# Ring sizes of 3, 3 and 4 for 4, 2 and 3, with newly ordered instruction lists, in a four-layer graph attention kernel

## Chip, cores and metric

The kernel runs on one core of one Trainium2 chip. The metric is the device time of one launch in microseconds (us). Before the change the median of three runs is 4340.65 us, with 4338.19 as the lowest and 4344.62 as the highest.

## What is computed

32 graphs of 512 nodes with 256 features share one adjacency matrix. Four layers follow each other, each with a residual sum and a layer norm. Layer 0 of the reference is two attention passes of its own, one without and one with the mask, between two dense layers. The kernel calls these two passes 0 and 1, and the three layers behind them 2, 3 and 4.

```python
def _layernorm(x, axis=-1, eps=1e-5):
    m = jnp.mean(x, axis=axis, keepdims=True)
    v = jnp.var(x, axis=axis, keepdims=True)
    return (x - m) / jnp.sqrt(v + eps)
...
# one layer with heads (here with 4; passes 0 and 1 have one head, layer 2 has 8)
e = e_src[:, :, None, :] + e_dst[:, None, :, :]
e = jnp.where(e >= 0, e, ALPHA * e)
e = jnp.where(mask, e, NEG_INF)
attn = jax.nn.softmax(e, axis=2)
h_prime = jnp.einsum('bijh,bjhd->bihd', attn, q)
return jax.nn.elu(h_prime.reshape(B, N, H * D))
...
x = _layernorm(x + _L0_gnn_ref(...), axis=-1)
x = _layernorm(x + _L1_gnn_ref(...), axis=-1)
x = _layernorm(x + _L2_gnn_ref(...), axis=-1)
x = _layernorm(x + _L3_gnn_ref(...), axis=-1)
```

## The kernel before

**Work and rounds.** The kernel is a software pipeline over the 32 graphs. The table `SCHEDULE` holds one list of steps for each engine. An engine works its list off once in a round, strictly in order. A word such as `~~heads.2.4.0` names a step and its place (layer 2, head 4, half 0); each `~` puts the step one round behind, so that in one round the engines work on up to four graphs. `whole_iteration` (L442) writes the list out four times ahead of a loop, 28 times as the body of a hardware loop and three times behind it, and leaves out the steps of graphs that do not exist. So the lists alone set the order of work, and the place where a list is cut is the place where its engine jumps back.

**One layer.** `xT` transposes the nodes on TensorE, and ScalarE copies the result out. `h` is the projection, together with the two score columns of each head. `rows` turns the source scores into rows; ScalarE copies them out (L1012), and SyncE writes them to DRAM (`fw`, L538) and then reads one row for each head back, spread over 128 partitions (`f1`, L546), into a ring of buffers `f1_rows`. VectorE takes a maximum (`rows`), TensorE spreads it (`score`), and ScalarE makes the exponents (`exps`). VectorE then forms `products` and `rest1` (L834, L841), which split the values into three bf16 parts, and GpSimd forms the third part (`rest2`, L597).

**Heads.** For each head ScalarE's `step` (L1060, four instructions) writes a 0/1 matrix into a buffer `tm`, as soon as its row is there and its buffer is free. VectorE's `T` (L848) takes the minimum with the mask. For layers 3 and 4 `N` (L854) writes the rest of the mask into a buffer `nm`. TensorE then multiplies by each (`heads` and `heads_n`, L1207, 32 matmuls in half 0 and 16 in half 1), and VectorE's `combine` reads the results. Layer 2 has no `N` and uses four products `all_v` (L1235) in its place; its first `combine` waits for all four.

**Rings.** The users of `tm`, `nm` and `f1_rows` take the slots in turn, in the order of the lists:

```python
def ring(users, n):
    slot = {job: k % n for k, job in enumerate(users)}
```

A round has 16 users of `tm`, 8 of `nm` and 18 of `f1_rows`. A `tm` slot is free when the product of its last user is done, and for layers 3 and 4 its `N` too. The eight PSUM banks are given out in the same way, by the order of TensorE's list (`bank_of`); the `skip` words only shift this count.

**Passes 0 and 1** have one head. Their weights are made by VectorE (`wide_weights`, L734; `mask`, L739), and `wide_out.0` and `h.0` are the longest products. Pass 0 also has a denominator `den`: GpSimd adds up the four weight tiles in three additions (`pT_sum`, L608), TensorE multiplies by ones, and VectorE takes the reciprocal (L743). `mlp1` and `mlp2` are the dense layers, `load_x`, `load_res` and `store_y` are GpSimd's transfers, and `norm` is the layer norm's last step. Told from `xT.3` on, TensorE's round ends in `wide_out.0.3`, `oT`, `wout` and `mlp2`.

Of the kernel before, what the change touches and what calls it, by code (L numbers as in the profile page):

```python
# [30 lines left out]
TM_RING, NM_RING, F1_RING = 4, 2, 3  # L31
# [7 lines left out]
        ~~~heads_n.3.1.0 ~~~heads.3.0.1 ~~~heads.3.1.1 ~~~heads.3.2.0 ~~score.1 ~~~heads_n.3.1.1
        ~~~heads.3.2.1 ~~~heads_n.3.2.0 ~~~heads.3.3.0 ~skip.0 ~~~heads_n.3.2.1 ~~~heads_n.3.3.0  # L40
        ~~~heads.3.3.1 ~~~heads_n.3.3.1 ~mlp1.2 ~mlp1.3 ~skip.1 ~~wide_out.1.0 ~~wide_out.1.1 ~~wide_out.1.2
        ~~res.0 ~~wide_out.1.3 ~~res.1 ~~~xT.4 ~~~h.4.0 ~~~h.4.1 ~~~h.4.2 ~~~h.4.3 ~~~rows.4 ~h.0.0 ~~~score.4
        ~h.0.1 ~h.0.2 ~~xT.2 ~h.0.3 ~~h.2.0 ~~h.2.1 ~~h.2.2 ~~h.2.3 ~rows.0 ~skip.4 ~~rows.2 ~~~heads_n.4.0.0
        ~~~heads_n.4.0.1 ~~~heads.4.0.0 ~~score.2 ~~~heads_n.4.1.0 ~~~heads_n.4.2.0 ~~~heads.4.0.1
        ~~~heads.4.1.0 ~score.0 ~~~heads.4.1.1 ~~~heads.4.2.0 ~~~heads_n.4.1.1 ~~~heads.4.3.0 ~~~heads.4.2.1
        ~~~heads_n.4.2.1 ~~~heads.4.3.1 ~~~skip.3 ~~~heads_n.4.3.0 ~~~heads_n.4.3.1 ~~all_v.0 ~~all_v.1
        ~~all_v.2 ~~heads.2.0.0 ~~heads.2.0.1 ~~all_v.3 ~~heads.2.1.0 ~den ~~heads.2.2.0 ~~heads.2.1.1
# [1242 lines left out]
```

## Time and profile before

| what | us |
|---|---|
| median of three runs | 4340.65 |
| the profiled execution | 4348.97 |
| its span, first to last instruction | 4347.4 |
| TensorE busy | 3976.1 (91% of the span) |
| VectorE busy | 3716.2 (85%) |
| ScalarE busy | 2568.0 (59%) |
| GpSimd busy | 1011.0 (23%) |
| mean granted TensorE clock, share of full speed | 0.983 |

The busy times are sums over the whole span. The profiled execution is 1.6 us longer than its span and 8.3 us longer than the median of the three runs. TensorE's busy share is 0.9 or more in nearly all slices, with the first and the last as exceptions, where the pipeline fills and drains.

### The profile page before, as it was taken

To read this page: it belongs to the slowest core of one execution; us is meant where nothing else is said; L and a number is where in the kernel's file an instruction comes from. 1 tells how busy PE (TensorE), PEld (TensorE's weight loads), DVE (VectorE), ACT (ScalarE), POOL (GpSimd) and SP (SyncE) were. 2 spreads that over 40 slices of the span, in tenths; PEclk is the share of its full clock that TensorE was granted. 3 is DMA by queue.
4 is the path that set the end of the run, shared out by engine and by line. 5 is a ranking of instruction groups with operands and counts; after the bars stand their busy time and mean duration, and the time that the engine had idled before them with its cause. 6 is when DMAs were issued, how large, how long until landed. Compare 5 with 4: busy or idle time off the path is not lost.

```text
span 4347.4 us, 126452 instructions
## 1 busy us (share of the span) xinstructions
PE 3976.1 (91%) x48676; PEld 3041.4 (70%) x48676; DVE 3716.2 (85%) x7308; ACT 2568.0 (59%) x4935; POOL 1011.0 (23%) x716
## 2 busy tenths in 40 slices
...
GB/s 75 39 45 60 41 50 53 55 43 60 41 50 53 55 43 60 41 50 53 55 44 60 41 49 55 55 44 60 40 47 57 53 46 60 40 47 57 48 38 30
DMA packets 108343, 217.10 MB, mean 50 GB/s; under 512 B 17824, under 2 KB 19616, under 8 KB 107744
## 3 DMA queue, kind: packets, MB, share of 16 engines
...
q14 instruction: 159, 1.30, 0.1%
...
## 4 chain that ended last, share of the span: by engine, by line
PE 47%; DVE 18%; ACT 13%; issue 11%; DMA 8%; POOL 2%; DVEq 1%; SPq 0%; ACTq 0%; POOLq 0%
PE bank L1126 28%; PE bank L1207 12%; ACT tm L1060 7%; DMA f_rows<-f_dram 6%; DVE tm L848 3%; PE bank L1252 3%; PE bank L1118 2%; DVE regionA L734 2%; POOL hpA L608 2%; DMA f_dram<-rows 2%; PE bank L1163 1%; DVE nm L854 1%; DVE tC L920 1%; DVE bn L805 1%; ACT xTC L962 1%
## 5 line engine op out<-in xcount | busy, mean ns | idle before, releaser
L1060 ACT ACTIVATE tm<-f_rows,steep 128x512 bf16<-128x512 f32 x2048 | 1297.3, 711 | 142.1 <-DMA f_rows<-f_dram 77.4
L591 POOL TENSOR_TENSOR rstd<-ve,minus_half 128x4 f32<-128x4 f32 x128 | 130.9, 1023 | 2261.2 <-DVE ve L813 2261.2
L597 POOL TENSOR_TENSOR regionC<-regionC 128x520 bf16<-128x520 f32 x256 | 431.0, 1707 | 604.7 <-DVE regionC L841 604.7
L1207 PE MATMUL bank<-regionC,nm 128*128 128x65 bf16 x12288 | 455.3, 195 | 47.3 <-DVE nm L854 31.1
L1207 PE MATMUL bank<-regionC,tm 128*128 128x65 bf16 x12288 | 445.9, 194 | 40.9 <-DVE tm L848 40.6
L1207 PEld LDWEIGHTS bank<-regionB,tm 128*128 128x128 bf16 x12288 | 410.5, 97 | 92.8 <-issue 87.9
L1126 PE MATMUL bank<-regionA 128*128 128x512 f32 x1024 | 471.9, 604 | 1.3 <-DVE hpA L754 1.3
L1126 PE MATMUL bank<-wx,regionA 128*128 128x256 f32 (+1 forms) x2048 | 464.7, 382 | 5.0 <-DVE hpB L788 4.3
L1207 PEld LDWEIGHTS bank<-regionC,nm 128*128 128x128 bf16 x12288 | 417.5, 98 | 56.9 <-issue 39.6
L1207 PEld LDWEIGHTS bank<-regionC,tm 128*128 128x128 bf16 x12288 | 409.8, 97 | 54.4 <-issue 41.4
L1207 PE MATMUL bank<-regionB,tm 128*128 128x66 bf16 x12288 | 418.1, 194 | 12.2 <-DVE tm L848 12.1
L1126 PEld LDWEIGHTS bank<-wx,regionA 128*128 128x128 f32 x2048 | 381.8, 190 | 59.0 <-DVE hpB L788 4.6
L848 DVE TENSOR_TENSOR tm<-tm,maskT 128x2048 bf16<-128x2048 bf16 x256 | 357.5, 1396 | 36.1 <-ACT tm L1060 36.0
L854 DVE TENSOR_TENSOR nm<-maskT,tm 128x2048 bf16<-128x2048 bf16 x256 | 342.5, 1338 | 29.1 <-PE bank L1207 26.5
L848 DVE TENSOR_TENSOR tm<-tm,priorT 128x2048 bf16<-128x2048 bf16 x256 | 357.1, 1405 | 11.2 <-ACT tm L1060 11.2
L1126 PEld LDWEIGHTS bank<-regionA 128*128 128x128 f32 x1024 | 185.5, 191 | 188.9 <-issue 186.7
L1126 PE MATMUL bank<-xTA,w 128*128 128x512 f32 x512 | 238.1, 608 | 37.1 <-issue 35.8
L1046 ACT ACTIVATE vhC<-hpC 128x512 f32<-128x512 f32 x128 | 79.6, 622 | 321.3 <-DVE hpC L900 321.3
L1126 PE MATMUL bank<-hB,regionB 128*128 128x259 f32 x1024 | 254.2, 395 | 16.0 <-DVE regionB L739 16.0
L1126 PE MATMUL bank<-wx,xTC 128*128 128x264 f32 x1024 | 250.4, 398 | 19.7 <-ACT xTC L962 19.7
L597 POOL TENSOR_TENSOR regionB<-regionB 128x528 bf16<-128x528 f32 x128 | 198.9, 1582 | 230.1 <-DVE regionB L841 230.1
L1126 PEld LDWEIGHTS bank<-hB,regionB 128*128 128x128 f32 x1024 | 190.0, 193 | 78.3 <-DVE regionB L739 36.6
...
## 6 DMA issues: line engine op xcount, KB each, us to landing
...
f_dram<-rows SPq DMA_DIRECT2D x64, 2.0 KB
```

The lines of the kernel that those rows point to most:

```text
L591: gp.tensor_tensor(ly.rstd[:, :], ly.ve[:, :], minus_half[:, :], ALU.pow).then_inc(ly.rstd_ready.sem, 1)
L597: gp.tensor_tensor(flat(x2, t), flat(x1, t), upper(x1, t), ALU.subtract).then_inc(L[l].rest2_ready.sem, 1)
L608: gp.tensor_tensor(A.pT_sum, A.pT_sum if k else A.pT[:, 0, :], A.pT[:, k + 1, :], ALU.add).then_inc(pT_summed.sem, 1)
L734: dve.tensor_scalar(st.pT[:, t, :], st.rb[:, :], ly.v[:, t, 0:1], ly.u[:, t, 0:1], ALU.mult, ALU.max).then_inc(ly.pT_steps.sem, 1)
L848: dve.tensor_tensor(x, x, mask, ALU.min).then_inc(L[l].T_ready.sem, 1)
L854: dve.tensor_tensor(nm[nm_slot[job]][:, :, :].rearrange("p t n -> p (t n)"), maskT[:, :, :].rearrange("p t n -> p (t n)"), tm[tm_slot["T", ...
L1046: act.activation(piece, y, ACT.Relu, scale=-1.0).then_inc(ly.below_ready.sem, 1)
L1060: act.activation(tm[tm_slot[job]][:, t, :], f1_rows[f1_slot["f1", l, h]][:, :], ACT.Relu, scale=STEEP, bias=L[l].steep[:, t, h:h + 1]).the ...
L1118: last = pe.transpose(out[:, n * P:(n + 1) * P], src[:, t, k * P:(k + 1) * P], ident[:, :])
L1126: last = pe.matmul(out[:, 0:n], lhsT(k), rhs(k), start=(k == 0), stop=(k == K - 1))
L1207: last = pe.matmul(out[:, t * n:(t + 1) * n], w[:, j, t * P:(t + 1) * P], x, start=(t == 0 and j == 0 and part == 0), stop=(t == NT - 1 an ...
L1252: last = pe.matmul(out[:, n * D:(n + 1) * D], Bs.xT[:, k, t * P:(t + 1) * P], woT[:, k, :], start=(k == 0), stop=(k == KD - 1))
```

## The change

Three numbers change, and every list is given a new order. The steps, their number and what each does stay as they are.

```diff
-TM_RING, NM_RING, F1_RING = 4, 2, 3
+TM_RING, NM_RING, F1_RING = 3, 3, 4
...
     "tensor": """
-        ~mlp1.0 ~mlp1.1 ~~rows.1 ~~~heads.3.0.0 ~~~heads_n.3.0.0 ~~~heads.3.1.0 ~~~heads_n.3.0.1
...
+        ~~heads.2.4.0 ~~heads.2.4.1 ~wide_out.0.2 ~~skip.3 ~~heads.2.5.0 ~~heads.2.5.1 ~~heads.2.6.0
...
     "gpsimd": """
-        load_x ~~rstd.2 ~load_res ~~~rstd.4 ~~~store_y ~~rest2.3.0 ~~rest2.3.1 ~~rest2.3.2 ~~rest2.3.3
+        load_x ~load_res ~~rstd.2 ~~~rstd.4 ~~rest2.3.0 ~~rest2.3.1 ~~rest2.3.2 ~~rest2.3.3 ~~~store_y
```

Most of the order stays. These pieces move, told from one `xT.3` of TensorE to the next:

- TensorE: `mlp1.2`, `mlp1.3` and `score.1` now stand ahead of layer 3's heads, `h.0.0` among these heads, and `h.0.1` ahead of `xT.4`. Head 3 of layer 4 (`heads.4.3`, `heads_n.4.3`) has moved from the end of layer 4 to the middle of layer 2. `heads.2.0.0` stands ahead of the first `all_v`. The list is cut ahead of `heads.2.4.0`; it was cut ahead of `mlp1.0`.
- VectorE: `norm.4` stands behind the first steps of layer 3, `norm.1` ahead of layer 4's `products`, `T.4.3`, `N.4.3` and `combine.4.3` within layer 2's. The cut is at `combine.2.0.1`.
- ScalarE: `step.4.2` stands between `rows.0` and `rows.2`, `xT.2` behind `step.4.0`, `step.4.3` ahead of `step.2.4`, where the cut is.
- SyncE: `fw.1` stands ahead of `f1.3.2`. GpSimd: `store_y` stands behind layer 3's `rest2`, `load_res` one step earlier.

Of the 16 users of the `tm` ring the last (`4.3`) and the first (`2.4`) now share slot 0 directly, since 16 is not a multiple of 3.

The three places below are given as the built programs have them, in the copy of the list just ahead of the loop. The lines of the changed kernel are lower by one.

**ScalarE, from layer 4's later steps to layer 2's exponents.** `steep4` marks a `step` of layer 4, `hB` the copies of `h.2`, `rows` 2x512 is `rows.0` and 16x512 is `rows.2`, and the last three rows are `exps.2`. Before:

```order
L1060 ACTIVATE tm3<-f1_rows0,steep4 128x512 x4
L962 ACTIVATE regionA<-bank6 128x256
L962 ACTIVATE regionA<-bank7 128x258
L962 ACTIVATE hB<-bank0 128x272
L962 ACTIVATE hB<-bank1 128x272
L962 ACTIVATE hB<-bank2 128x272
L962 ACTIVATE hB<-bank3 128x272
L1012 ACTIVATE rows<-bank4 2x512
L1012 ACTIVATE rows<-bank6 16x512
L1028 ACTIVATE regionB<-u2_2 128x32
L1029 ACTIVATE regionB<-u2_2 128x32
L1032 ACTIVATE r2<-z2 128x32
```

The change:

```order
L961 ACTIVATE regionA<-bank4 128x258
L1059 ACTIVATE tm0<-f1_rows3,steep4 128x512 x4
L961 ACTIVATE hB<-bank5 128x272
L961 ACTIVATE hB<-bank7 128x272
L961 ACTIVATE hB<-bank0 128x272
L961 ACTIVATE hB<-bank1 128x272
L1011 ACTIVATE rows<-bank6 2x512
L1059 ACTIVATE tm1<-f1_rows0,steep4 128x512 x4
L1011 ACTIVATE rows<-bank2 16x512
L1027 ACTIVATE regionB<-u2_2 128x32
L1028 ACTIVATE regionB<-u2_2 128x32
L1031 ACTIVATE r2<-z2 128x32
```

The `regionA` rows are the copies of `h.0.3`. One `step` of layer 4 stands behind them now, ahead of `hB`'s four copies, and another between the two `rows`.

**TensorE, from the end of layer 4 to `den`.** `regionC,nm` and `regionC,tm` are heads of layers 3 and 4, `regionB,tm` heads of layer 2, `priorT` is `all_v`, `hpA,ones` is `den`. Before:

```order
L1207 MATMUL bank1<-regionC,nm1 128x65 x48
L1235 MATMUL bank2<-regionB,priorT 128x264 x12
L1235 MATMUL bank3<-regionB,priorT 128x264 x12
L1235 MATMUL bank4<-regionB,priorT 128x264 x12
L1207 MATMUL bank5<-regionB,tm0 128x66 x48
L1235 MATMUL bank6<-regionB,priorT 128x264 x12
L1207 MATMUL bank7<-regionB,tm1 128x66 x32
L1126 MATMUL bank0<-hpA,ones 128x512
L1207 MATMUL bank1<-regionB,tm2 128x66 x32
L1207 MATMUL bank7<-regionB,tm1 128x66 x16
```

The change:

```order
L1169 MATMUL bank2<-dg0,ones 128x1
L1206 MATMUL bank3<-regionB,tm2 128x66 x32
L1234 MATMUL bank4<-regionB,priorT 128x264 x12
L1234 MATMUL bank5<-regionB,priorT 128x264 x12
L1206 MATMUL bank3<-regionB,tm2 128x66 x16
L1234 MATMUL bank6<-regionB,priorT 128x264 x12
L1206 MATMUL bank7<-regionB,tm0 128x66 x32
L1234 MATMUL bank0<-regionB,priorT 128x264 x12
L1206 MATMUL bank7<-regionB,tm0 128x66 x16
L1125 MATMUL bank1<-hpA,ones 128x512
```

`heads.2.0.0` now comes ahead of all four `all_v`, heads 0 and 1 are done before `den`, and `nm1` of head 3 of layer 4 no longer stands ahead of them.

**VectorE, around pass 0's weights.** `priorT` is `T` of layer 2, `qC` and `vhC` are `combine` of layer 4, `zbA<-f1_rows` and `regionA` make pass 0's weights. Before:

```order
L883 TENSOR_TENSOR qC<-bank1,r4 128x260
L886 TENSOR_TENSOR vhC<-bank7,qC 128x4x65
L848 TENSOR_TENSOR tm0<-tm0,priorT 128x2048
L734 TENSOR_SCALAR regionA<-zbA,v0,u0 128x512
L848 TENSOR_TENSOR tm1<-tm1,priorT 128x2048
L734 TENSOR_SCALAR regionA<-zbA,v0,u0 128x512
L848 TENSOR_TENSOR tm2<-tm2,priorT 128x2048
L848 TENSOR_TENSOR tm3<-tm3,priorT 128x2048
```

The change:

```order
L847 TENSOR_TENSOR tm2<-tm2,priorT 128x2048
L885 TENSOR_TENSOR vhC<-bank4,qC 128x4x65
L695 COPY M0<-bank2 128x1
L882 TENSOR_TENSOR qC<-bank6,r4 128x260
L885 TENSOR_TENSOR vhC<-bank7,qC 128x4x65
L699 TENSOR_TENSOR u2_0<-regionA,M0 128x4
L704 TENSOR_SCALAR zbA<-f1_rows0,M0 128x512
L847 TENSOR_TENSOR tm0<-tm0,priorT 128x2048
L733 TENSOR_SCALAR regionA<-zbA,v0,u0 128x512 x3
L882 TENSOR_TENSOR qC<-bank0,r4 128x260
L733 TENSOR_SCALAR regionA<-zbA,v0,u0 128x512
L885 TENSOR_TENSOR vhC<-bank1,qC 128x4x65
```

Before, four `T` of layer 2 alternate with the last weights. Now one `T` stands ahead of the pass 0 scores, one behind them, and the other two follow behind `combine.2.0.1`.

## Rows read from the trace of the kernel before

**Rows 1.** GpSimd in order of time: start, length (us), engine, line, count, idle before. Early, late.

```profile
426.93 0.81 POOL L572 DMA_DIRECT2D x_in<-in_x_dram  x1
...
3950.71 0.80 POOL L572 DMA_DIRECT2D x_in<-in_x_dram  x1
```

**Rows 2.** TensorE in order of time, one round, from one xT.3 on.

```profile
2030.12 1.04 PE L1118 MATMUL bank<-ident,xC 128*128 128x128 f32 x8
...
2042.72 3.69 PE L1126 MATMUL bank<-xTA,w 128*128 128x512 f32 x8 [1.40 <-issue]
...
2047.23 1.21 PE L1207 MATMUL bank<-regionC,tm 128*128 128x65 bf16 x32 [0.38 <-DVE tm L848]
2049.24 1.19 PE L1207 MATMUL bank<-regionC,nm 128*128 128x65 bf16 x32 [0.81 <-DVE nm L854]
2051.12 1.18 PE L1207 MATMUL bank<-regionC,tm 128*128 128x65 bf16 x32 [0.69 <-DVE tm L848]
...
2053.01 1.19 PE L1207 MATMUL bank<-regionC,nm 128*128 128x65 bf16 x32 [0.21 <-DVE nm L854]
...
2066.84 4.80 PE L1126 MATMUL bank<-hB,regionB 128*128 128x259 f32 x20 [0.32 <-DVE regionB L739]
...
2074.35 1.09 PE L1118 MATMUL bank<-ident,xC 128*128 128x128 f32 x8
...
2084.41 7.20 PE L1126 MATMUL bank<-wx,regionA 128*128 128x256 f32 x32
2091.45 1.03 PE L1118 MATMUL bank<-ident,xB 128*128 128x128 f32 x8
...
2123.59 1.12 PE L1126 MATMUL bank<-hpA,ones 128*128 128x512 f32 x2 [0.89 <-POOL hpA L608]
...
2148.45 1.09 PE L1118 MATMUL bank<-ident,hpB 128*128 128x128 f32 x8
```

**Rows 3.** Waits over the whole span: us in total, times, longest.

```profile
PE bank L1126 <- issue: 36.7, 28, 1.7
```

**Rows 4.** ScalarE in order of time, the same round, fourth layer's rows to second layer's.

```profile
2080.80 0.58 ACT L1012 ACTIVATE rows<-bank 8x512 f32<-8x512 f32 x1 [0.75 <-PE bank L1163]
...
2085.88 5.01 ACT L1060 ACTIVATE tm<-f_rows,steep 128x512 bf16<-128x512 f32 x8 [0.65 <-DMA f_rows<-f_dram]
...
2094.30 1.07 ACT L962 ACTIVATE xTB<-bank 128x512 f32<-128x512 f32 x2
...
2097.70 0.65 ACT L962 ACTIVATE regionA<-bank 128x256 f32<-128x256 f32 x2
2098.23 0.98 ACT L962 ACTIVATE hB<-bank 128x272 f32<-128x272 f32 x3
...
2100.16 1.24 ACT L1012 ACTIVATE rows<-bank 2x512 f32<-2x512 f32 x2
```

**Rows 5.** VectorE in order of time, the same round.

```profile
2047.04 1.96 DVE L854 TENSOR_TENSOR nm<-maskT,tm 128x2048 bf16<-128x2048 bf16 x1
...
2090.35 1.21 DVE L848 TENSOR_TENSOR tm<-tm,maskT 128x2048 bf16<-128x2048 bf16 x1
...
2104.38 2.48 DVE L834 TENSOR_TENSOR regionB<-hB,regionB 128x512 f32<-128x512 f32 x4
2106.79 2.41 DVE L841 TENSOR_TENSOR regionB<-regionB 128x1056 f32<-128x1056 f32 x2
2109.77 1.44 DVE L854 TENSOR_TENSOR nm<-maskT,tm 128x2048 bf16<-128x2048 bf16 x1 [0.57 <-PE bank L1207]
...
2112.14 1.30 DVE L705 TENSOR_SCALAR zbA<-f_rows,M 128x512 f32<-128x512 f32 x1
```

**Rows 6.** GpSimd in order of time, the same round.

```profile
2108.11 6.26 POOL L597 TENSOR_TENSOR regionB<-regionB 128x528 bf16<-128x528 f32 x4 [6.59 <-DVE regionB L841]
2115.91 1.27 POOL L608 TENSOR_TENSOR hpA<-regionA 128x512 f32<-128x512 f32 x1 [1.55 <-DVE regionA L734]
2118.90 2.09 POOL L608 TENSOR_TENSOR hpA<-hpA,regionA 128x512 f32<-128x512 f32 x1 [1.71 <-DVE regionA L734]
```

More of the change, by code:

```diff
@@ L37 @@
     "tensor": """
-        ~mlp1.0 ~mlp1.1 ~~rows.1 ~~~heads.3.0.0 ~~~heads_n.3.0.0 ~~~heads.3.1.0 ~~~heads_n.3.0.1
[L39 to L47, printed above, removed]
@@ L76 @@
-    "scalar": """
-        ~~~elu.4.0 ~~all_v.2 ~~all_v.3 ~~step.2.5 ~elu.0.0 ~~step.2.6 ~~~elu.4.1 ~elu.0.1 ~~step.2.7 ~elu.0.2
-        ~~oT ~elu.0.3 ~mlp2.0 ~~xT.3 ~~h.3.0 ~mlp2.1 ~~h.3.1 ~~h.3.2 ~~h.3.3 ~~rows.3 ~~exps.3 ~h.1.0 xT.0
-        ~h.1.1 ~~step.3.0 ~h.1.2 ~h.1.3 ~~step.3.1 ~rows.1 ~~step.3.2 ~~step.3.3 mlp1.0 mlp1.1 ~exps.1
-        ~~elu.3.0 ~~elu.3.1 mlp1.2 mlp1.3 ~elu.1.0 ~~xT.4 ~elu.1.1 ~~h.4.0 ~~h.4.1 ~~h.4.2 ~~h.4.3 ~~rows.4
-        h.0.0 ~~exps.4 ~~step.4.0 ~~step.4.1 h.0.1 ~~step.4.2 h.0.2 ~xT.2 ~~step.4.3 h.0.3 ~h.2.0 ~h.2.1
-        ~h.2.2 ~h.2.3 rows.0 ~rows.2 ~exps.2 ~step.2.0 ~step.2.1 exps.0 ~step.2.2 ~all_v.0 ~all_v.1 ~step.2.3
-        ~step.2.4""",
+        ~~heads.2.4.0 ~~heads.2.4.1 ~wide_out.0.2 ~~skip.3 ~~heads.2.5.0 ~~heads.2.5.1 ~~heads.2.6.0
@@ new lines @@
+        ~~heads.2.6.1 ~~heads.2.7.0 ~~heads.2.7.1 ~wide_out.0.3 ~~oT ~~wout.0 ~~wout.1 ~mlp2.0 ~mlp2.1 ~~xT.3
+        ~~h.3.0 ~~h.3.1 ~~h.3.2 ~~h.3.3 ~~rows.3 ~h.1.0 ~h.1.1 ~~score.3 ~h.1.2 xT.0 ~h.1.3 mlp1.0 ~rows.1
+        mlp1.1 mlp1.2 mlp1.3 ~score.1 ~~heads_n.3.0.0 ~~heads.3.0.0 ~~heads.3.1.0 ~~heads.3.0.1 h.0.0
+        ~~heads_n.3.0.1 ~~heads_n.3.1.0 ~~heads.3.1.1 ~~heads.3.2.0 ~~heads_n.3.1.1 ~~heads_n.3.2.0
+        ~~heads_n.3.2.1 ~~heads.3.2.1 skip.0 skip.1 ~~heads_n.3.3.0 ~~heads_n.3.3.1 ~~heads.3.3.0
```

69 lines of the change are left out of this document (40 added, 29 removed).

## The prediction

> **What bounds the kernel now.** I began with the starts of one transfer that GpSimd issues once in a round [rows 1]. The two rows are 27 rounds apart, so a round takes (3950.71 - 426.93) / 27 = 130.51 us, and the span of 4347.4 us is 31 rounds and 302 us of filling and draining. A change to the order of the lists must show in the length of the round; the 302 us are the way of one graph through the same steps, and I leave them as they are. The profiled execution (4348.97 us) lies 8.3 us above the median of the runs; I work out a difference and take it from the median.
>
> Then I followed TensorE through one round [rows 2], from the `xT.3` at 2030.12 to the next one, 130.58 us later. It rarely stands still, yet it waits in a dozen places of 0.2 to 1.4 us. The longest, 1.40 us, has no producer: it is the jump back at `mlp1.0`, and it comes 28 times, 36.7 us in all [rows 3]. Most of the others are waits for a matrix from VectorE at the start of layer 3's heads. The bound is thus not one engine. TensorE has the most work, and the other engines' chains hand it something a little late here and there. All steps stay, so the sum is about which handovers are late in the new order.
>
> **The change, part by part.** I walk the new order with measured durations, from `xT.3` (time 0) to the next `xT.3`.
>
> *From xT.3 to xT.4.* Before, this takes 2074.35 - 2030.12 = 44.23 us [rows 2]. `mlp1.2`, `mlp1.3` and `h.0.0` now fill the time in which the first `T` and `N` of layer 3 are made, and the jump back is elsewhere. Six waits go: 1.40 + 0.38 + 0.81 + 0.69 + 0.21 + 0.32 = 3.81 us. Each also costs the overlap of neighbouring groups, 2084.41 + 7.20 - 2091.45 = 0.16 us, six times 0.96. Two tiles of `h.0` come in; two take 2091.45 - 2084.41 = 7.04 us. The sum is 44.23 - 3.81 - 0.96 + 7.04 = 46.5. It needs the rows of layer 3 in time, and `store_y`, which ran beside their loads, has moved away. Where `norm.4` now stands, VectorE has room, since the head of layer 3 waits for TensorE.
>
> *From xT.4 to the rows of layer 4.* Nothing changes here: from `xT.4` to the end of ScalarE's `rows.4` it is 2081.38 - 2074.35 = 7.03 us, and until the first `step` has its row 2085.88 - 2081.38 = 4.50 us [rows 2, 4]. That is time 58.0.
>
> *ScalarE's block up to rows.2.* Now three `step`s stand ahead of the copy of `rows.2`, and the copies `xT.2`, `h.0.3` and `h.2` between them. A `step` is 5.01 / 2 = 2.5 us; so 7.5 + 1.07 + 0.65 + 1.3 (four copies at 0.98 / 3) + 1.24 = 11.8 us [rows 4], without a gap, and `rows.2` is out at 69.8. Before, that is at 2101.40 - 2030.12 = 71.3. But TensorE, which has already done two tiles of `h.0` early, is through with layer 4's first products sooner than that and must wait for `score.2`. This is the first new wait, about 2 us.
>
> *VectorE's block up to T.2.0.* Behind `rows.2` stand `T.4.2`, `N.4.2`, both `products.2` (2.48 us), both `rest1.2` (2.41 us) and `T.2.0` [rows 5]. With 1.21 us for a `T` or `N` and an estimated 1.3 us for the small ones (a maximum and `combine.4.0.0` are the largest) this is 3.63 + 4.89 + 1.3 = 9.8 us. GpSimd's `rest2.2` runs beside the last of it. An `N` beside the same `rest2.2` took 1.44 in place of 1.21 us [rows 5, 6]; the worst `N` beside another `rest2` took 1.96. So the extra is 0 to 0.75 us, and I take 0.2 by the nearest row. `heads.2.0.0` starts at 79.8. It stands ahead of `all_v`, which would be ready earlier: the second new wait, about 1.5 us.
>
> The Trainium skill, SBUF — State Buffer, section "Who interferes with whom", says that a VectorE instruction with two inputs in SBUF and a GpSimd instruction that reads SBUF exclude each other, so that the later one stands still until the other has finished. By that rule VectorE would pay a whole GpSimd piece at each meeting; what that gives is a rival below.
>
> *To den.* VectorE needs some 4.6 us more for two weights of pass 0 (`zbA` 1.30, `T.2.1` 1.21, the rest small, an estimate), and then GpSimd's additions take 1.27 + 2.09 + 2.09 = 5.5 us [rows 5, 6], with hops 5.6. `den` starts at 90.0. Before it is at 2123.59 - 2030.12 = 93.5 [rows 2], after a wait of 0.89; a wait of about the same size stays.
>
> *From den to oT.* Before this takes 2148.45 - 2123.59 = 24.86 us [rows 2]. Head 3 of layer 4 has come in, 96 matmuls at 1.05 us for 32 (1.21 less the overlap of 0.16), 3.1 us; half of head 1 has gone out, 0.5 us. Then there is one wait that the ring of three makes. `step.2.4` writes the slot of `heads.4.3` and can start only when that product is done. Behind it come `elu.0.0` and `fold.0.0`, on which `T.2.4` waits in VectorE's list: 2.5 + 2.0 + 0.7 + 1.2 = 6.4 us (the middle two are estimates: three ScalarE instructions and one of VectorE on 512 columns). TensorE has `heads_n.4.3`, half a head and `wide_out.0.1` for cover, some 5.6 us. 0.8 us are open. The jump back is now at this same place and runs beside this wait. The bounds are 0 and 1.4 us [rows 2]; I take 0.8. So 24.86 + 3.1 - 0.5 + 0.8 = 28.3, and `oT` is at 118.3.
>
> *From oT to xT.3.* 2160.70 - 2148.45 = 12.25 us, with the order unchanged on TensorE; the next `xT.3` is at 130.5.
>
> The new round is 130.5 us against 130.58. Six waits go and three of some 4.3 us in all come. That is -0.1 us a round, or -3 us over 31 rounds, so **4338 us**. The ring of `nm` with three slots and the fourth row slot bring nothing of their own: `nm` ended waits of VectorE only where I now see a TensorE that is late anyway, and rows were late only by fractions [rows 4].
>
> **The rivals.** A difference below 0.2%, 8.7 us or 0.28 us a round, is about what a measurement of this kernel can't tell from none.
>
> *Faster: VectorE reaches the weights of pass 0 unhindered.* The 1.30 us of `zbA` was measured beside `rest2.2` [rows 5, 6]. In the new order `rest2.2` starts further ahead of it. If it costs half, if `T.2.0` is not slowed and if part of the small instructions hides in the waits, `den` comes 1.0 us earlier, and each round gains that: 31 us, 4307 us. For it: 75.5 + 6.3 puts the end of `rest2.2` close to `zbA`. Against it: TensorE itself is only about 1 us ahead of `den`.
>
> *Slower: VectorE behind GpSimd in the block that decides.* The first `N` of layer 3 took 0.75 us more beside a `rest2` than a free one [rows 5]. If the second `rest1.2` and `T.2.0` each lose that, this adds 1.3 us a round, 40 us in all: 4378 us. It decides from 0.4 us a round on. For it: the block has no gap, and GpSimd starts `rest2.2` as soon as the first `rest1.2` is done. Against it: the `N` beside `rest2.2` lost only 0.23 us.
>
> *Slower by the full lock.* If `rest1.2`, `T.2.0` and `zbA` each stand still for one GpSimd piece of 6.26 / 4 = 1.57 us [rows 6], this is 4.7 in place of the 1.0 us charged, 3.7 us a round, 4338 + 115 = 4453 us. The measured `N` speaks against it. This is the Trainium skill's rule from above taken at its word.
>
> *Slower: the rows of layer 3 behind fw.1.* SyncE now sends `f1.3.2` only when ScalarE has copied `rows.1`. If it lands 1 us late, `mlp1.3` and `h.0.0` slip by as much, since ScalarE works them off behind that `step`: 4338 + 31 = 4369 us. A load that waited in SyncE's list before did so for 0.65 us [rows 4], so less is likelier.
>
> *The pace does not hang on these places at all*, and the round stays at 130.58: 4341 us.
>
> **How the numbers follow.** My walk, within 0.6 us a round either way: 0.44 (of this 0.10 faster, 0.22 same, 0.12 slower). Faster by VectorE: 0.28. VectorE behind GpSimd: 0.13. Full lock: 0.02. Rows late: 0.09. No effect: 0.04, same. So faster 0.38, same 0.26, slower 0.36. The range reaches from the faster rival, with some more for the 0 us bound of the wait at `heads.2.4.0`, to VectorE behind GpSimd, with some more for the 1.4 us bound: 4295 to 4390. The walk's own range is 4319 to 4357.
>
> **What would show it.** Right: the wait for "issue" at `mlp1` is gone; waits of TensorE at layer 3's first heads are nearly gone; new ones of 1 to 2.5 us stand at `score.2` (for VectorE's `dg`) and at `heads.2.0.0` (for `tm`), and one near 0.8 us at `heads.2.4.0`; `den` waits for GpSimd near time 90; the round is 130.2 to 130.9 us. Wrong: a round below 130 without the wait at `score.2`, or above 131 with `mlp1.3` late on ScalarE, or a filling and draining that differs from 302 us by more than 8 us.

## The result and the profile after

The changed kernel takes 4413.28 us (median of 4 runs, 4410.13 to 4415.18) against 4342.64 us for the kernel before, run on the same chip. The ratio is 1.0163, 95% interval 1.0145 to 1.018. It is **slower by 1.6%, 70.6 us**, and outside the predicted range of 4295 to 4390. The profiled execution is 4414.26 us long, with a span of 4412.7 us.

I read it in the order of the prediction. First the same transfer of GpSimd as in [rows 1], 26 rounds apart, and two starts in a row (start in us, length, engine, line):

```profile
551.94 0.80 POOL L571 DMA_DIRECT2D x_in<-in_x_dram  x1
683.21 0.80 POOL L571 DMA_DIRECT2D x_in<-in_x_dram  x1
...
4005.87 0.80 POOL L571 DMA_DIRECT2D x_in<-in_x_dram  x1 [0.53 <-issue]
```

A round takes (4005.87 - 551.94) / 26 = 132.84 us in the mean, 2.33 more than before, which is 72 us over 31 rounds. Filling and draining take 4412.7 - 31 x 132.84 = 295 us instead of 302. The rounds differ: the first takes 683.21 - 551.94 = 131.27, others 133.1 or 134.9. Before, hardly any round differed.

TensorE in the round from `xT.3` at 2853.31 to the next, 133.1 us later, answers to [rows 2]:

```profile
2899.45 1.04 PE L1117 MATMUL bank<-ident,xC 128*128 128x128 f32 x8
...
2923.66 0.38 PE L1169 MATMUL bank<-dg,ones 16*128 16x8 f32 x2 [1.93 <-DVE dg L684]
...
2934.22 1.20 PE L1206 MATMUL bank<-regionB,tm 128*128 128x66 bf16 x32 [2.78 <-DVE tm L847]
...
2943.25 1.10 PE L1125 MATMUL bank<-hpA,ones 128*128 128x512 f32 x2
...
2953.68 3.68 PE L1125 MATMUL bank<-regionA 128*128 128x512 f32 x8
2959.27 2.51 PE L1206 MATMUL bank<-regionB,tm 128*128 128x66 bf16 x48 [1.92 <-DVE tm L847]
2961.59 4.45 PE L1125 MATMUL bank<-regionA 128*128 128x512 f32 x8
2965.88 4.71 PE L1206 MATMUL bank<-regionB,tm 128*128 128x66 bf16 x144
...
2974.08 1.09 PE L1117 MATMUL bank<-ident,hpB 128*128 128x128 f32 x8
```

The numbers in brackets are TensorE's waits: 1.93 us at `score.2`, 2.78 at `heads.2.0.0`, 1.92 at `heads.2.4.0`. `den` has none. Behind the third wait 48 matmuls take 2.51 us, where the same 48 took 1.66 to 1.68 in the kernel before, and a `wide_out` of 8 takes 4.45, while its neighbour takes 3.68. The windows of the same stretch say why (start and end, length, TensorE's busy time with the number of matmuls, PEclk, and two columns on DMA; PEclk is the granted clock as a share of full speed):

```profile
2953.00:2957.00 4.00, 4.00 (x36) 1.00 0.02 6
2957.40:2959.20 1.80, 0.00 (x0) 1.00 0.00 0
2959.30:2959.70 0.40, 0.40 (x13) 1.00 0.00 0
2959.80:2961.00 1.20, 1.20 (x27) 0.50 0.36 125
2961.00:2963.00 2.00, 2.00 (x17) 0.50 0.21 65
2963.00:2966.00 3.00, 3.00 (x11) 0.97 0.00 0
```

TensorE comes out of the wait at full clock, and about half a microsecond later the clock falls to 0.50, 1.2 in place of 2.4 GHz. Between 500 and 4100 us the clock records of the changed kernel hold 32 such stretches, and those of the kernel before none. 14 of them come with the wait at `heads.2.4.0`, 12 with that at `score.2`, 6 with that at `heads.2.0.0`. A stretch can begin in the last part of its wait or up to some 2 us behind it.

What a low stretch costs depends on what stands behind it. In the round that begins at 3385.81 it comes with the wait at `score.2`:

```profile
3456.47 0.38 PE L1169 MATMUL bank<-dg,ones 16*128 16x8 f32 x2 [1.93 <-DVE dg L684]
3456.79 1.87 PE L1206 MATMUL bank<-regionC,nm 128*128 128x65 bf16 x48
3458.47 1.95 PE L1206 MATMUL bank<-regionC,tm 128*128 128x65 bf16 x32
3460.23 1.72 PE L1206 MATMUL bank<-regionC,nm 128*128 128x65 bf16 x32
...
3467.03 1.19 PE L1206 MATMUL bank<-regionB,tm 128*128 128x66 bf16 x32 [1.34 <-DVE tm L847]
```

The three groups behind it took 1.69, 1.18 and 1.18 us in the round above. But `heads.2.0.0` still starts 10.56 us behind `score.2`, as in that round, since it waits for VectorE: the wait is 1.34 us instead of 2.78 and has taken up the loss. Each of the 26 whole rounds between 500 and 4100 us, counted from `xT.3` to `xT.3`, has a low stretch. The 11 with one at `score.2` alone take 131.6 to 132.1 us, the 9 with one at `heads.2.4.0` alone 133.1 to 133.2, the 5 with one at each of the two later waits 134.3 to 134.6; the last one has a longer stretch at `heads.2.0.0` and takes 134.1.

So two things are lost. In the round from 2853.31 the low clock costs (2.51 - 1.67) + (4.45 - 3.68) = 1.61 us, and without it the round would take 133.1 - 1.6 = 131.5 us. That is 1.0 us more than before, 31 us over 31 rounds, and 132.84 - 131.5 = 1.3 us in the mean are left for the clock, 41 us. This division is an estimate, as no such round is free of a low stretch.

TensorE's waits in total, against [rows 3]:

```profile
PE bank L1206 <- DVE tm L847: 137.6, 66, 8.1
PE bank L1169 <- DVE dg L684: 79.2, 37, 6.6
PE bank L1125 <- issue: 0.8, 1, 0.8
```

(The numbers are us in total, times and the longest.) The wait for "issue" is gone from the steady rounds, and those for `tm` and `dg` have come. VectorE ahead of `heads.2.0.0`, against [rows 5]:

```profile
2925.99 1.27 DVE L833 TENSOR_TENSOR regionB<-hB,regionB 128x512 f32<-128x512 f32 x2
2927.20 0.16 DVE L717 TENSOR_SCALAR z<-z 128x32 f32<-128x32 f32 x1
2927.30 1.26 DVE L840 TENSOR_TENSOR regionB<-regionB 128x1056 f32<-128x1056 f32 x1
2928.48 0.42 DVE L882 TENSOR_TENSOR qC<-bank,r 128x260 f32<-128x260 f32 x1
2928.82 2.91 DVE L833 TENSOR_TENSOR regionB<-hB,regionB 128x512 f32<-128x512 f32 x2
2931.76 1.26 DVE L840 TENSOR_TENSOR regionB<-regionB 128x1056 f32<-128x1056 f32 x1
2932.94 1.22 DVE L847 TENSOR_TENSOR tm<-tm,priorT 128x2048 bf16<-128x2048 bf16 x1
```

There is no gap, and one pair of `products.2` takes 2.91 us, the other 1.27. The slow one stands beside GpSimd's first two `rest2.2` (2928.64 to 2931.18).

### The profile page after: what moved, and what is told of

It reads as the page before. It is cut to its first block, busy times and chain, and to the rows that moved or that the text cites. A ratio compares the mean times of both kernels' runs of the same rounds, so it can differ in the third digit from the quotient of the medians.

```text
span 4412.7 us, 126200 instructions
## 1 busy us (share of the span) xinstructions
PE 3994.8 (91%) x48676; PEld 3069.7 (70%) x48676; DVE 3687.1 (84%) x7308; ACT 2586.4 (59%) x4935; POOL 1026.2 (23%) x716
## 4 chain that ended last, share of the span: by engine, by line
PE 65%; DVE 14%; issue 8%; ACT 8%; DMA 4%; DVEq 1%; POOL 0%; ACTq 0%; SPq 0%; POOLq 0%
PE bank L1125 37%; PE bank L1206 17%; PE bank L1234 4%; DVE tm L847 3%; ACT tm L1059 3%; DVE regionB L833 3%; PE bank L1251 3%; PE bank L1117 3%; DMA f_rows<-f_dram 3%; DVE zbA L742 2%; PE bank L1162 2%; ACT rows L1011 1%; DMA f_dram<-rows 1%; ACT xTB L961 1%; ACT xTC L961 1%
## 5 line engine op out<-in xcount | busy, mean ns | idle before, releaser
L596 POOL TENSOR_TENSOR regionC<-regionC 128x520 bf16<-128x520 f32 x256 | 499.4, 1975 | 424.7 <-DVE regionC L840 424.7
L1206 PE MATMUL bank<-regionB,tm 128*128 128x66 bf16 x12288 | 454.7, 197 | 138.8 <-DVE tm L847 135.4
L1206 PEld LDWEIGHTS bank<-regionB,tm 128*128 128x128 bf16 x12288 | 435.2, 99 | 207.1 <-issue 101.2
L590 POOL TENSOR_TENSOR rstd<-ve,minus_half 128x4 f32<-128x4 f32 x128 | 142.5, 1113 | 1337.7 <-DVE ve L812 1337.6
L847 DVE TENSOR_TENSOR tm<-tm,maskT 128x2048 bf16<-128x2048 bf16 x256 | 346.7, 1354 | 24.3 <-ACT tm L1059 22.9
L847 DVE TENSOR_TENSOR tm<-tm,priorT 128x2048 bf16<-128x2048 bf16 x256 | 309.4, 1219 | 2.6 <-ACT tm L1059 2.5
L578 POOL DMA_DIRECT2D xB<-in_x_dram x32 | 24.1, 752 | 1161.6 <-DVE tB L904 1122.7
L596 POOL TENSOR_TENSOR regionB<-regionB 128x528 bf16<-128x528 f32 x128 | 177.9, 1410 | 256.8 <-DVE regionB L840 256.8
L1125 PEld LDWEIGHTS bank<-wx,xTC 128*128 128x128 f32 x1024 | 187.1, 192 | 72.5 <-ACT xTC L961 41.8
L1125 PE MATMUL bank<-hB,regionB 128*128 128x259 f32 x1024 | 234.0, 386 | 0.6 <-ACT regionA L961 0.5
```

The lines of the kernel that those rows point to most:

```text
L590: gp.tensor_tensor(ly.rstd[:, :], ly.ve[:, :], minus_half[:, :], ALU.pow).then_inc(ly.rstd_ready.sem, 1)
L596: gp.tensor_tensor(flat(x2, t), flat(x1, t), upper(x1, t), ALU.subtract).then_inc(L[l].rest2_ready.sem, 1)
L847: dve.tensor_tensor(x, x, mask, ALU.min).then_inc(L[l].T_ready.sem, 1)
L1125: last = pe.matmul(out[:, 0:n], lhsT(k), rhs(k), start=(k == 0), stop=(k == K - 1))
L1206: last = pe.matmul(out[:, t * n:(t + 1) * n], w[:, j, t * P:(t + 1) * P], x, start=(t == 0 and j == 0 and part == 0), stop=(t == NT - 1 an ...
```

## The experiments

Times are medians; the kernel before, run beside each set, was at 4341.9, 4346.2, 4343.0, 4342.5 and 4341.9 us. In the diffs of the lists only the words that move stand, with their neighbours.

### Is it the clock, or the waits, or the rings? (e1 to e4)

**e1.** TensorE is given something to do in the three waits:

```diff
+FILLS = {(2, 0): 66, (2, 4): 44, ("M", 2): 44}
...
+                def fill(out, n):
+                    for _ in range(n):
+                        pe.matmul(out[:, 0:64], ident16[:, :], ident16[:, 0:64], start=True, stop=True, skip_group_check=True)
...
+                    if half == 0 and (l, h) in FILLS:
+                        fill(begin(("T", l, h)), FILLS[l, h])
                     if half == 0:
                         pe.wait_ge(L[l].T_ready.sem, L[l].T_ready.upto(r, h + 1))
```

`score` has the same for its own bank.

> The changed kernel with small matmuls (ident16 by ident16, 64 columns) put ahead of three waits of TensorE, into the bank that the waiting job will write anyway: 44 ahead of score.2, 66 ahead of heads.2.0.0, 44 ahead of heads.2.4.0. They take up most of each wait and end before what is waited for. Theory (clock): the changed kernel's round is 132.84 us in the mean, but 131.28 where the granted clock does not fall; the fall to 0.5 comes from standing still in the three new waits. With TensorE at work there the low stretches (32 between 500 and 4100 us) go, the round is 131.3, and the time falls by 1.56 x 31 = 48 us, to about 4365. Rival (waits alone): the time lost is in the waits, and the low clock is either of no cost or comes from something else: the low stretches stay and the time stays at 4413 within 8 us. If the small matmuls overrun the waits, the time goes up instead.

Measured: 4383.14 us, ratio 1.0094 (1.0077 to 1.0111), and no low stretch. TensorE ahead of `heads.2.0.0`:

```profile
2651.72 2.10 PE L1219 MATMUL bank<-ident 128*128 128x64 bf16 x66
2654.57 1.20 PE L1210 MATMUL bank<-regionB,tm 128*128 128x66 bf16 x32 [0.75 <-DVE tm L849]
```

30 us are won by work whose result is thrown away. So the low clock is a cost of its own, and it comes from standing still. It is less than the 48 us expected: the 131.28 us of the expectation lay between two transfers of GpSimd, and from `xT.3` to `xT.3` no round is below 131.5; the round of e1 is 131.88 us in the mean, 131.5 at the shortest. At `heads.2.4.0`, where the jump back is, the small matmuls overran: three of the 44 came after a gap of 0.47 us, and the product starts 1.84 to 2.39 us behind the end of the one ahead, where it was 1.92. The Trainium skill, TensorE: Matmul & The Clock Gate, section "What's actually happening", says that the clock is held back by default and that the engine's activity lets it go; e1 agrees with this, by 0 stretches against 32.

**e2.** VectorE's `T.2.4` goes ahead of `fold.0.0`:

```diff
-~~~combine.4.3.1 ~~~quotient.4.0 ~~combine.2.2.1 ~~combine.2.2.2 ~~combine.2.3.0 ~fold.0.0 ~~T.2.4
+~~~combine.4.3.1 ~~T.2.4 ~~~quotient.4.0 ~~combine.2.2.1 ~~combine.2.2.2 ~~combine.2.3.0 ~fold.0.0
```

> One VectorE step moved in the changed kernel: T.2.4 ahead of quotient.4.0 in place of behind fold.0.0. Theory (order on VectorE): TensorE's wait of 1.92 us at heads.2.4.0 is made by elu.0.0 and fold.0.0 in front of T.2.4; it falls to 0.2 or less, 1.7 us a round, 53 us; the low stretches of the clock that come right behind this wait go too, about half of the 48 us that they cost: 4413 - 53 - 24 = 4336. Rival (ring): the wait is made by the slot of heads.4.3 and step.2.4 alone, so that T.2.4 can't be earlier in any place of the list: 4413 within 8 us.

Measured: 4380.77 us, ratio 1.0094 (1.0077 to 1.011), 21 low stretches. The wait at `heads.2.4.0` is gone, so it was made by VectorE's order. But 32 us are won, not 77, since the next handovers are late in its place:

```profile
2676.89 1.71 PE L1206 MATMUL bank<-regionB,tm 128*128 128x66 bf16 x48 [0.97 <-DVE tm L847]
2678.83 1.67 PE L1206 MATMUL bank<-regionB,tm 128*128 128x66 bf16 x48 [0.23 <-DVE tm L847]
```

Six rounds have no low stretch and take 130.95 to 131.28 us, some 0.5 less than the 131.5 of the changed kernel, though a wait of 1.92 went and only 1.20 came. The 11 rounds with a low stretch at `score.2` take as long, 130.91 to 131.34, and the 9 with one at `heads.2.0.0` 132.1 to 133.7. So the low clock at `score.2` costs nothing here.

**e3.** On ScalarE the copy of `rows.2` goes ahead of `step.4.2`.

> One ScalarE step moved in the changed kernel: step.4.2 behind the copy of rows.2. Theory: the wait of 1.93 us at score.2 goes and the whole block behind it starts that much earlier, up to den: 1.9 us a round, 60 us, and the low stretches behind score.2 go too (a third of the 48 us): 4413 - 60 - 16 = 4337. Rival (the wait moves on): the chain T.4.2, N.4.2, products.2 on VectorE is then bound by step.4.2, which is later by 0.6 us, or TensorE meets the time won as a longer wait at heads.2.0.0: less than 15 us are won.

Measured: 4418.01 us, ratio 1.0175 (1.0155 to 1.0196); the rival holds. `rows.2` is out earlier, but VectorE is still busy with `T.4.1` and `N.4.1`, and `score.2` waits about 1.5 us instead of 1.93. `heads.2.0.0` waits 2.79, as before the edit.

**e4.** `TM_RING, NM_RING, F1_RING = 4, 2, 4`, with the changed kernel's lists.

> The changed kernel's lists with rings of 4, 2 and 4 in place of 3, 3 and 4. Theory (ring): with four tm slots step.2.4 need not wait for heads.4.3, the wait at heads.2.4.0 goes (1.9 us a round, 59 us, and some 24 us of low clock): 4413 - 83 = 4330, less what two nm slots cost where N.3.x or N.4.x now has to wait. Rival (order): VectorE's list holds T.2.4 behind fold.0.0, so the wait stays as it is: 4413 within 8 us, or slower by new waits for nm.

Measured: 4421.7 us, ratio 1.0182 (1.0165 to 1.0199); the rival holds, with a cost on top. The wait at `heads.2.4.0` is 1.94 us with four slots as it was with three. ScalarE now has a gap of 6.07 us for `hpA` ahead of `elu.0.0`, since the chain through `den`, its reciprocal and `divide.0` ends at the same time as that through the slot. And with two `nm` slots a new wait of 1.09 us stands in layer 3. So three `tm` slots are not the cause of the wait at `heads.2.4.0`, and the new order has a use for the third `nm` slot.

### The same wait in the kernel before (e5 to e7)

**e5** and **e7** change one number in `heads`, **e6** is e5 with the small matmuls:

```diff
-                        pe.wait_ge(L[l].T_ready.sem, L[l].T_ready.upto(r, h + 1))
+                        pe.wait_ge(L[l].T_ready.sem, L[l].T_ready.upto(r, 8 if (l, h) == (2, 4) else h + 1))
```

In e7 the 8 is a 7. e6 has `FILLS = {(2, 4): 98}` with it.

> The kernel before with one wait made longer on purpose: TensorE starts heads.2.4.0 only when T.2.7 is done, in place of T.2.4. By the trace of before T.2.7 ends at 2142.01 and TensorE is at this place at 2138.43, so it stands still for 3.5 us in every round. Theory (clock): behind such a wait the granted clock falls to 0.5 also in this kernel, which has no such stretch otherwise; 3.5 x 31 = 108 us for the wait and up to 1.65 x 31 = 51 us for the low clock: 4342 + 159 = 4501. Rival (the low clock belongs to the changed lists or rings, not to waits): no low stretch, 4342 + 108 = 4450.

> The same as e5 with 98 small matmuls (3.1 us) ahead of the wait, so that TensorE stands still for only 0.4 us. Theory (clock): no low stretch, and the time is that of the wait alone, 4342 + 108 = 4450, about 50 us less than e5. Rival: e5 and e6 take the same time within 10 us.

> The kernel before with a smaller wait at the same place: heads.2.4.0 waits for T.2.6, which ends at 2139.84, so TensorE stands still for 1.5 us a round, about what the jump back costs it at mlp1.0. Theory: a wait of this size, like the 1.40 us at the jump, does not bring the clock down: 1.5 x 31 = 46 us, 4388. Rival (each wait of over 1 us counts): low stretches in at least half of the rounds, 4388 + 25 to 51 = 4413 to 4439.

| run | wait at heads.2.4.0 | low stretches | us | ratio (95%) |
|---|---|---|---|---|
| e5 | 3.39 us | 24 | 4497.53 | 1.0356 (1.0339 to 1.0373) |
| e6 | 3.39, mostly filled | 1 | 4450.95 | 1.0243 (1.0226 to 1.026) |
| e7 | 1.31 us | 0 | 4391.52 | 1.011 (1.0093 to 1.0127) |

All three are within 4 us of the theory's number. The same 192 matmuls in e7 and in e5:

```profile
2554.11 6.22 PE L1207 MATMUL bank<-regionB,tm 128*128 128x66 bf16 x192 [1.31 <-DVE tm L848]
```

```profile
2610.88 8.67 PE L1207 MATMUL bank<-regionB,tm 128*128 128x66 bf16 x192 [3.39 <-DVE tm L848]
```

and the windows of e5 over these:

```profile
2611.00:2614.00 3.00, 3.00 (x58) 0.50 0.02 5
2614.00:2617.00 3.00, 3.00 (x62) 0.53 0.00 0
```

In the old lists with the old rings the wait of 3.39 us brings the clock down in 24 of some 27 rounds, that of 1.31 us in none, and the same 3.39 us, filled, in one. So neither the new lists nor the new rings are needed for the low clock.

### Where VectorE loses time (e8)

```diff
-~products.2.0 ~score.2.2 ~rest1.2.0 ~~combine.4.0.0 ~products.2.1 ~rest1.2.1 ~T.2.0
+~products.2.0 ~score.2.2 ~products.2.1 ~rest1.2.0 ~~combine.4.0.0 ~rest1.2.1 ~T.2.0
```

> The changed kernel with both products.2 ahead of the first rest1.2, as in the kernel before. GpSimd's rest2.2 starts behind the first rest1.2, and products.2.1 (the pair of 2.91 us) then stands ahead of it. Theory (VectorE loses time beside GpSimd by what runs there, and this is what made the wait at heads.2.0.0 2.8 us in place of my 1.5): the pair takes 1.27 us, rest1.2.1 or T.2.0 loses at most 0.8, the wait at heads.2.0.0 falls by 0.8 to 1.6 us and the round with it: 4413 - 25 to 50 = 4363 to 4388. Rival (the same loss falls on whatever runs beside rest2.2, or den is then bound by GpSimd, which starts 1.2 us later): 4413 within 10 us.

Measured: 4405.86 us, ratio 1.0137 (1.0119 to 1.0155), within the 10 us of the rival. VectorE, and the first two pieces of GpSimd's `rest2.2`:

```profile
2525.57 1.28 DVE L833 TENSOR_TENSOR regionB<-hB,regionB 128x512 f32<-128x512 f32 x2
2526.77 1.24 DVE L840 TENSOR_TENSOR regionB<-regionB 128x1056 f32<-128x1056 f32 x1
2527.94 0.41 DVE L882 TENSOR_TENSOR qC<-bank,r 128x260 f32<-128x260 f32 x1
2528.28 1.99 DVE L840 TENSOR_TENSOR regionB<-regionB 128x1056 f32<-128x1056 f32 x1
2530.19 2.08 DVE L847 TENSOR_TENSOR tm<-tm,priorT 128x2048 bf16<-128x2048 bf16 x1
...
2528.09 1.07 POOL L596 TENSOR_TENSOR regionB<-regionB 128x528 bf16<-128x528 f32 x1 [6.78 <-DVE regionB L840]
2529.11 2.08 POOL L596 TENSOR_TENSOR regionB<-regionB 128x528 bf16<-128x528 f32 x1
```

The pair takes 1.28 us now, but `rest1.2.1` takes 0.75 more than the free 1.24 and `T.2.0` 0.86 more than 1.22. That is 1.61 us, against 1.64 on the pair before. The loss beside `rest2.2` stays and falls on what runs there.

The rows show how it comes about. The first piece ends at 2529.16, and `rest1.2.1`, begun at 2528.28, ends 1.11 us behind that, nearly its free length. The second piece, begun at 2529.11, ends at 2531.19, 0.92 us behind `rest1.2.1`, and `T.2.0` ends 1.08 us behind the second piece. So the two engines take turns, and each instruction does its work when the other's is over. The Trainium skill (SBUF — State Buffer, "Who interferes with whom") calls this an exclusive lock, and the trace agrees. In these rows a VectorE instruction loses a little less than what is left of GpSimd's piece when it begins, and so at most one piece of 1.07 us. The 1.57 us of my full-lock rival were 6.26 / 4, and two of those four pieces, 2.02 and 2.04 us long, had themselves stood still for VectorE; my 0.2 us came from an `N` that began at 2109.77, when a piece had only 0.36 us left. It was a matter of phase, not of the kind of instruction.

### Both parts together, and attempts to go on (e9 to e14)

**e9** is e2 with `FILLS = {(2, 0): 66, ("M", 2): 44}`.

> e2 (T.2.4 early) with the small matmuls of e1 ahead of score.2 (44) and heads.2.0.0 (66), the two long waits that e2 keeps. Theory: both effects are separate and add up. e2's rounds without a low stretch take 130.95 us against 130.58 of the kernel before; with none left the time is 4342 + 0.37 x 31 = 4353, or up to 4362 if the small matmuls overrun as in e1. Rival (what e1 won was the wait at heads.2.4.0 alone): e9 stays at e2's 4381 within 8 us.

Measured: 4365.12 us, ratio 1.005 (1.0033 to 1.0066), no low stretch, 131.13 us a round. The effects add up: 48 of the 70.6 us are back, by one step moved and 110 matmuls with no use. The waits at `score.2`, `heads.2.0.0` and `heads.2.6.0` are as long as in e2, only filled or short, and some 22 us stay lost.

**e10** is e2 with the tiles of `h.0` later (ScalarE's copies likewise), **e11** moves `h.0.3` and `rows.0` behind `rows.2` as well:

```diff
-~~heads.3.0.1 h.0.0 ~~heads_n.3.0.1
+~~heads.3.0.1 ~~heads_n.3.0.1
...
-~res.0 h.0.1 ~res.1
+~res.0 h.0.0 ~res.1
...
-~~rows.4 h.0.2 ~~score.4 ~xT.2 skip.4 h.0.3
+~~rows.4 h.0.1 ~~score.4 ~xT.2 skip.4 h.0.2 h.0.3
```

> e2 with the four tiles of h.0 one place later on TensorE (and their copies on ScalarE): h.0.0 no longer among layer 3's heads but between the two res, h.0.1 behind rows.4, h.0.2 and h.0.3 behind xT.2. Theory (one chain through layer 3 and 4 sets the round: VectorE is without a gap from products.4 to T.2.0, and TensorE's waits at score.2 and heads.2.0.0 are its shadow): layer 3's last product and xT.4 come 3.5 us earlier, rows.2 stays where it is, the waits at score.2 and heads.2.0.0 shrink by about 2 us in all, and the low stretches with them: 4381 - 62 = 4319, 4290 to 4340. Rival (TensorE meets T.3.x or N.3.x late where h.0.0 covered it, or VectorE's block begins no earlier): 4381 within 10 us, or more.

> e10 with h.0.3 and rows.0 moved on behind rows.2 (TensorE and ScalarE), and VectorE's two steps for rows.0 behind rest1.2.0. Theory: rows.2 is now 3.5 us earlier too and h.0.3 (3.6 us of TensorE) stands where the wait at score.2 was; VectorE's block begins up to 3.5 us earlier, and both waits go: 130.58 less 1 to 2 us a round, 4280 to 4315. Rival (pass 0's chain rows.0, f1.0.0, zbA, den is late now): a wait at den of over 1 us, and 4340 or more.

Measured: 4454.36 us (1.0256, 1.0239 to 1.0273) and 4571.57 us (1.052, 1.05 to 1.0539). My theory of one chain that begins in layer 3 falls. Where `h.0.0` stood TensorE now waits for VectorE:

```profile
2634.74 1.19 PE L1206 MATMUL bank<-regionC,nm 128*128 128x65 bf16 x32 [1.67 <-DVE nm L853]
...
2640.74 1.42 PE L1206 MATMUL bank<-regionC,nm 128*128 128x65 bf16 x39 [0.84 <-DVE nm L853]
```

2.5 of the 3.5 us are lost on the spot, and `score.2` still waits 1.93. In e11 `den` is not late, as the rival had it; TensorE waits for VectorE's `combine` of layer 4 instead (4.2 us at most, 102.6 us in all for `vhC`), which now stands behind the steps for `rows.0`.

**e12** is e9 with `T.2.6` and `T.2.7` earlier, **e13** is e12 without small matmuls, **e14** is e12 with `combine.4.0.0` behind `T.2.0`:

```diff
-~~T.2.5 ~~~residual3.4.0.0 ~~combine.2.3.2 ~~~residual3.4.0.1 ~~combine.2.4.0 ~divide.1 ~~combine.2.4.1 ~~T.2.6 ~fold.0.1 ~~combine.2.4.2 ~~T.2.7
+~~T.2.5 ~~combine.2.3.2 ~~T.2.6 ~~combine.2.4.0 ~divide.1 ~~combine.2.4.1 ~~T.2.7 ~~~residual3.4.0.0 ~~combine.2.4.2 ~~~residual3.4.0.1 ~fold.0.1
...
-~~step.2.5 ~~~elu.4.0 ~~step.2.6 ~~step.2.7 ~elu.0.1
+~~step.2.5 ~~step.2.6 ~~step.2.7 ~~~elu.4.0 ~elu.0.1
```

> e9 with the handovers behind T.2.4 made earlier too: on ScalarE elu.4.0 behind step.2.7, on VectorE T.2.6 ahead of combine.2.4.0 and divide.1, T.2.7 ahead of fold.0.1, and the two residual3.4.0 behind T.2.7. Theory: the waits of 0.97 and 0.23 us at heads.2.6.0 and heads.2.7.0 are VectorE's order again; they go, 1.2 x 31 = 37 us: 4365 - 37 = 4328, faster than the kernel before (4343) by 0.3%. Rival (the time won ends as a wait of the same size at oT, since hpB comes from the last combine, or at the next round's head): 4365 within 8 us.

> e12 without the small matmuls. Theory (clock): the waits of 1.9 and 2.8 us at score.2 and heads.2.0.0 stay and bring the clock down again, about as in e2 against e9 (16 us): 4344. Rival (the low clock comes only where three such waits stand in a round): as e12 within 5 us.

> e12 with VectorE's combine.4.0.0 behind T.2.0 in place of ahead of products.2.1. Theory (VectorE's block without a gap decides when heads.2.0.0 starts): T.2.0 is 0.34 us earlier and the round as much shorter, 10 us: 4318. Rival (den is bound by pT_sum on GpSimd, or the bank of the first N of layer 4 comes free too late): 4328 within 4 us, or more.

Measured: e12 4467.59 us (1.0287, 1.0273 to 1.0301), e13 4512.33 (1.0386, 1.0371 to 1.0402), e14 4533.81 (1.0445, 1.043 to 1.0461). All three theories missed. In e12 the waits did move to `oT`, as its rival had it, where nothing is filled:

```profile
2601.19 1.10 PE L1119 MATMUL bank<-ident,hpB 128*128 128x128 f32 x8 [1.93 <-DVE hpB L901]
```

```profile
2600.00:2603.00 3.00, 1.10 (x8) 0.86 0.00 0
2603.00:2606.00 3.00, 2.98 (x7) 0.50 0.00 0
```

The low clock is back, with 25 stretches, so the step of 102 us from e9 to e12 is a wait of 1.93 us a round less the 0.4 saved at the heads (some 48 us), and the clock for the most part of the rest: the two rounds without a low stretch take 132.1 and 132.5 us, the mean is 134.4. e13 against e12 is the clock once more: 45 us, more than expected, with 50 stretches in place of 25. In e14 TensorE waits 2.78 us for the bank that `combine.4.0.0` frees, as its rival had it.

### The jump back alone (e15 and e16)

For these two, TensorE's list in the kernel before is cut at another place; the first part goes to the end with one `~` less. e15 cuts ahead of `den`, e16 ahead of `heads.2.4.0`, the place of the change:

```diff
-        ~mlp1.0 ~mlp1.1 ~~rows.1
...
-        ~wide_out.0.2 ~~heads.2.4.0
...
+        ~~heads.2.4.0 ~~heads.2.5.0
...
+        xT.0 ~h.1.3 mlp1.0 mlp1.1 ~rows.1
...
+        ~~skip.2 ~heads.2.3.1 wide_out.0.2
```

(The diff is that of e16.)

> The kernel before with TensorE's list cut ahead of den in place of ahead of mlp1.0; the order in which the steps follow each other stays as it is. Theory (the jump of 1.40 us is a cost of its own and hides beside the wait of 0.89 us for GpSimd): 1.40 - 0.51 = 0.9 us a round are won, 28 us, 4314. Rival (the first T of layer 3 comes from VectorE at a fixed time, so the wait of 0.81 us at heads.3.0.0 grows by what the jump gave back): 4342 within 8 us, or some 16 us slower by the 0.5 us that den now pays.

> The same with the cut ahead of heads.2.4.0, where TensorE does not wait in the kernel before. Theory (a jump costs 1.40 us wherever nothing hides it): 4342 within 6 us. Rival (as in e15: the time won at mlp1.0 goes into the wait behind it, and the jump is paid on top): 4342 + 1.4 x 28 = 4381.

Measured: e15 4328.95 us, ratio 0.997 (0.9958 to 0.9982); e16 4325.62 us, ratio 0.9964 (0.9951 to 0.9978). **Both are faster than both kernels**, by 13 and 16 us against the kernel before. The round is 129.75 and 129.74 us. e15 won about half of what was expected; for e16 both guesses were wrong. Layer 3's first heads in e16:

```profile
2551.07 1.21 PE L1207 MATMUL bank<-regionC,tm 128*128 128x65 bf16 x32 [0.53 <-DVE tm L848]
2553.06 1.22 PE L1207 MATMUL bank<-regionC,nm 128*128 128x65 bf16 x32 [0.79 <-DVE nm L854]
2555.13 1.19 PE L1207 MATMUL bank<-regionC,tm 128*128 128x65 bf16 x32 [0.85 <-DVE tm L848]
...
2557.12 1.19 PE L1207 MATMUL bank<-regionC,nm 128*128 128x65 bf16 x32 [0.31 <-DVE nm L854]
```

The four waits sum up to 2.48 us. Before, the same four were 0.38 + 0.81 + 0.69 + 0.21 = 2.09, with the 1.40 of the jump ahead of them [rows 2]. With two new waits of 0.17 us, ahead of `rows.1` and of `xT.4`, about half of the 1.40 goes into waits behind it, 0.73 us, where the rival of e15 had all of it. In e15 the wait of `den` for GpSimd is 0.90 us as before (0.89), so the jump hides beside it. And at the new place of e16 the jump costs nothing that the trace shows, though TensorE does not wait there. Why it costs 1.40 us at `mlp1.0` and none at `heads.2.4.0` stays open. What stands ahead of the jump differs: a `wide_out` of 3.68 us in 8 matmuls in e16, short pieces of `h.1` and `xT.0` before. No run separates this.

## Why the prediction was wrong

**xT.3 to xT.4: right.** Predicted 46.5 us, measured 2899.45 - 2853.31 = 46.14. The six waits went, and the two tiles came in at their price. `norm.4`, `store_y` and `fw.1` did no harm, so the rival with late rows is out.

**Up to rows.2 and score.2: right.** The copy of `rows.4` ended at 53.1 (53.5 predicted), that of `rows.2` at 69.2 (69.8), and `score.2` waited 1.93 us (about 2).

**VectorE's block: the step "I take 0.2 by the nearest row" was mis-sized.** The pair of `products.2` beside `rest2.2` lost 1.64 us. `heads.2.0.0` started at 80.9 instead of 79.8, after 2.78 us of waiting instead of 1.5. This is the mechanism of the rival "VectorE behind GpSimd", with its price of 1.3 us. I had bounded the loss by two rows of one kind, an `N`, and taken it once, where two instructions lost 0.8 us each; e8 shows the mechanism. My place for it was wrong too: the pair, not `rest1.2.1` and `T.2.0`.

**To den: the time right by luck.** `den` was at 89.9 (90.0 predicted), so the 1.1 us too many were taken back. VectorE's part was about right, 4.4 us for 4.6: `zbA` took 0.47 us instead of 1.30, as the faster rival hoped, but another small instruction (L699) 0.75 instead of 0.17. GpSimd's additions took 4.2 us instead of 5.5 (1.51 for the first, 2.69 for the other two):

```profile
2938.65 1.51 POOL L607 TENSOR_TENSOR hpA<-regionA 128x512 f32<-128x512 f32 x1 [2.54 <-DVE regionA L733]
2940.24 2.69 POOL L607 TENSOR_TENSOR hpA<-hpA,regionA 128x512 f32<-128x512 f32 x2
```

VectorE now stands still from 2940.78 to 2943.46, while before it ran two `T` (2118.65 and 2121.20) beside the later additions (2118.90 and 2121.44). So GpSimd was done just before TensorE came to `den`, and the wait that I had there did not come.

**den to oT: the wait "0.8 us" at heads.2.4.0 was mis-sized.** It was 1.92 us, above the bound of 1.4 that I took from a wait elsewhere. The chain itself was right, but between `elu.0.0` and `T.2.4` stood three pieces of `combine` and the estimate of the middle was short: the chain took 7.3 us from the end of `heads.4.3` (2951.9 to 2959.2), not 6.4, while TensorE's cover was 5.5 us, as predicted (5.6). That the ring of three makes it was only half true, since e4 has it with four slots. These 1.1 us a round are 34 us.

**What the walk did not have at all: the clock.** "The sum is about which handovers are late" priced every wait at its own length. Three waits of 1.92 to 2.78 us in a round brought TensorE to half clock at one or two of them as well. By the estimate from the rounds this is about 41 of the 70.6 us; e1 gives 30 of it back. The kernel before has no wait of this length in its steady rounds, and its clock of 0.983 is below 1 only in filling and draining. I read that number and did not ask what kept it high.

Without the clock the round would have been 131.5 against the 130.5 of the walk, so 4338 + 31 = 4369, inside the range. This 1.0 us is the 1.1 at `heads.2.4.0` less 0.1 elsewhere; the 1.1 at `heads.2.0.0` and the 0.4 won up to `xT.4` were both gone at `den`. So the term that took the time out of the range is the clock, which I had put at nothing. That mending this one wait would not bring 1.9 us a round is what e2 showed: the next handovers stood right behind it.
